# Another order of the same jobs on all five engines of a graph-network kernel

## What was changed

All five order strings are replaced; every job is still there once for each round, and no instruction of any job changes. The new lists were found by the same search from another start (the plain order of stages) with the same aim (a mix of planned end and mean finishing time). The banks of the PE jobs change with the order. The new PE list starts the first LSTM after two of the second round's U jobs and one Z (before: three U and two Z). In the last two rounds it puts LSTM steps between the jobs of the attention, and at the very end it has the O jobs in another order.

```diff
 PE_ORDER = """
...
-    U0@0 W@12 U1@3 Z0@4 U2@5 Z1@6 Y0@7 U3@0 Y1@1 Z2@2 H0@3 Z3@4 1: U0@6 0: Y3@5 Y2@7 1: U1@0 0: H1@1 1: Z0@4 Z1@2 0:
-    H2@3 P@5 H3@7 1: U2@0 0: E@61 L100@243 L101@572 1: Y0@4 0: L102@573 L103@162 1: Z2@5 U3@7 0: L200@302 L201@163
...
-    L431@2431 N0@0 3: H0@7 2: N3@5 3: H3@2 H1@4 H2@6 L102@310 L100@574 L101@263 L103@105 L201@742 2: GX3@6 GX1@1
-    GX0@0 GX2@5 3: L200@374 2: Q1@6 Q0@1 V1@5 V0@0 SC@7 3: L210@3641 L211@2507 2: AB1@4 AB0@1 MW1@6 MW0@3 3:
-    L301@507 2: O0@1 3: L300@426 2: O1@3 O2@0 O3@5 3: L311@7124 L310@6307 L321@1245 L320@6307 L401@214 N0@5 L400@630
-    N1@7 N2@1 L411@4253 L410@6024 L421@5310 L420@6235 L431@1407 OX2@3 L430@2651 NP1@4 OX1@0 GM0@7265 NP0@1 GM1 GM2
-    GX2 GX1 GX0 GX3 Q0@4 Q1@1 LG@6 SD SC V1@2 OX0@7 OX3@54 V0@1 AB1@2 AB0@6 MW0@1 MW1@2 OE0 O0 OE1 O1 OE2 O2 OE3 O3
+    U0@0 W@12 U1@3 Z0@4 U2@5 Y0@6 Z1@7 Z2@0 U3@1 Y1@2 1: U0@3 0: H0@4 Y2@5 Z3@7 H1@6 Y3@0 1: U1@1 0: P@2 H2@4 H3@5
+    E@76 1: Z0@0 0: L100@124 L102@351 L101@243 L103@567 1: Z1@1 0: L200@243 1: U2@7 0: L201@234 L210@5673 LN@4 1:
...
+    L421@5214 L420@6037 L431@2514 N1@6 L430@0372 N2@1 3: H3@6 2: N3@4 3: H1@5 2: N0@0 3: H2@3 H0@7 L102@214 L100@605
+    L101@372 L103@146 L201@057 L200@324 2: GX0@1 GX3@6 GX1@7 GX2@2 Q0@4 Q1@1 V1@6 V0@7 SC@0 3: L210@2341 L211@5760
+    2: AB1@3 AB0@2 3: L301@415 2: MW1@7 MW0@6 3: L300@032 L311@4157 2: O3@0 3: L310@6321 2: O0@5 3: L321@4706 2:
+    O1@3 3: L320@2154 2: O2@7 3: L400@063 L401@215 N0@4 L410@7630 L411@1254 N1@7 L420@6301 L421@2547 N2@6 L430@0135
+    L431@2476 GM0@1035 NP0@4 OX0@2 NP1@7 OX1@6 GM1 OX2@4 GM2 GX0 GX1 GX2 GX3 Q0@7 Q1@1 LG@0 OX3@35 SD SC V1@7 V0@1
+    AB1@7 AB0@0 MW0@1 MW1@7 OE0 OE1 O0 O1 OE3 O3 OE2 O2
 """
 ACT_ORDER = """
...
 DVE_ORDER = """
...
-    XL1 C430 NP1 S430 TP1 NP0 TP0 AP1 AP0 LP1 LP0 GX1 GX3 Q0 Q1 SCA SCB AB1 AB0 MW0 MW1 VT0 VT1 VT2 VT3 F2 F3
...
+    D420 N2 S421 R421 XL0 D421 C430 ST2 C431 S430 XL1 S431 NP0 TP0 NP1 XL2 TP1 AP0 LP0 AP1 LP1 GX1 GX3 Q0 Q1
+    SCA SCB AB1 AB0 MW0 MW1 VT0 VT1 VT2 VT3 F2 F3
 """
```

More of the change, by code:

```diff
@@ L77 @@
 PE_ORDER = """
-    U0@0 W@12 U1@3 Z0@4 U2@5 Z1@6 Y0@7 U3@0 Y1@1 Z2@2 H0@3 Z3@4 1: U0@6 0: Y3@5 Y2@7 1: U1@0 0: H1@1 1: Z0@4 Z1@2 0:
-    H2@3 P@5 H3@7 1: U2@0 0: E@61 L100@243 L101@572 1: Y0@4 0: L102@573 L103@162 1: Z2@5 U3@7 0: L200@302 L201@163
-    1: Y1@7 2: U0@6 1: Z3@1 0: LN@3 L210@0265 1: Y2@4 0: L211@2065 2: Z0@7 0: L301@304 2: U1@2 1: Y3@6 0: L300@531
-    2: Z1@0 0: L311@4253 L310@1024 2: U2@6 0: L321@5370 L320@1425 L400@370 2: U3@4 0: L401@125 L410@7302 N0@4 N1@1
-    L411@5307 L420@2650 N2@4 L421@3756 L430@0231 L431@7650 1: H2@4 H0@3 0: N3@1 1: H1@6 H3@7 2: Y0@5 Y1@0 1:
@@ L83 @@
[L83 to L87, removed]
@@ L88 @@
-    Z2@0 Z3@2 2: L201@371 1: GX2@5 GX0@4 GX1@6 GX3@7 3: Y3@2 2: L210@3417 L211@4310 L301@763 1: Q0@4 Q1@5 3: Y2@1 2:
-    L300@076 1: SC@4 2: L311@3570 1: V1@6 2: L310@3547 1: V0@2 AB0@0 AB1@6 2: L321@5724 1: MW1@3 MW0@0 2: L320@7156
-    1: O2@2 2: L401@430 L400@715 1: O1@6 O0@2 O3@4 2: L410@0371 L411@5620 L420@3175 N2@6 L421@2041 L430@3750 N1@6
-    L431@2431 N0@0 3: H0@7 2: N3@5 3: H3@2 H1@4 H2@6 L102@310 L100@574 L101@263 L103@105 L201@742 2: GX3@6 GX1@1
-    GX0@0 GX2@5 3: L200@374 2: Q1@6 Q0@1 V1@5 V0@0 SC@7 3: L210@3641 L211@2507 2: AB1@4 AB0@1 MW1@6 MW0@3 3:
@@ new lines @@
+    Y0@2 0: L211@6570 L301@345 1: U3@6 Z2@7 0: L300@032 L311@4516 1: Y1@3 0: L310@0275 1: Y2@4 0: L321@1630 1: Z3@2
+    0: L320@7546 N0@1 L400@302 L401@754 1: Y3@6 0: N1@1 2: U0@0 0: L411@2754 L410@3620 N2@7 2: Z0@1 0: L421@5463
+    L420@2057 2: U1@6 0: L431@1432 L430@0576 1: H0@1 H3@4 0: N3@3 2: Y0@2 1: H2@5 H1@0 2: U2@7 1: L100@613 2: Z2@4
+    1: L101@250 L102@761 L200@325 L103@071 2: Z1@6 0: GX0@2 GX1@5 GX3@7 GX2@1 2: U3@0 1: L201@527 2: Y2@3 0: Q0@4
+    Q1@0 1: L210@2715 2: Y1@4 1: L211@0637 L301@215 2: Z3@4 0: SC@6 3: U0@0 1: L300@371 2: Y3@5 3: Z0@2 0: V0@4 V1@6
@@ new lines @@
+    3: U1@0 1: L311@1736 0: AB0@2 AB1@4 3: Z1@0 1: L310@7153 0: MW1@6 MW0@4 1: L321@0271 0: O2@5 1: L320@3642 0:
+    O1@0 1: L401@715 0: O3@3 1: L400@462 3: U3@0 1: L411@1756 0: O0@4 1: L410@2371 3: U2@5 1: L421@6432 L420@7104
+    N1@5 N2@6 L431@3217 N0@0 L430@4523 2: H0@6 1: N3@1 2: H2@7 H3@0 H1@4 3: Y0@5 Y1@2 2: L102@361 L100@704 L101@356
+    L103@170 L201@435 3: Z2@6 2: L200@273 1: GX2@1 GX1@0 GX0@4 GX3@2 3: Z3@7 2: L210@3564 L211@1560 1: Q1@3 Q0@4
+    V0@7 2: L301@512 3: Y3@6 2: L300@043 1: SC@1 2: L311@5270 3: Y2@4 1: V1@3 2: L310@5217 1: AB1@6 AB0@0 2:
@@ new lines @@
+    L321@2513 1: MW0@7 MW1@6 2: L320@0524 1: O3@1 2: L400@367 L401@502 1: O1@4 O2@1 O0@3 2: L411@7052 L410@6407
+    L421@5214 L420@6037 L431@2514 N1@6 L430@0372 N2@1 3: H3@6 2: N3@4 3: H1@5 2: N0@0 3: H2@3 H0@7 L102@214 L100@605
+    L101@372 L103@146 L201@057 L200@324 2: GX0@1 GX3@6 GX1@7 GX2@2 Q0@4 Q1@1 V1@6 V0@7 SC@0 3: L210@2341 L211@5760
+    2: AB1@3 AB0@2 3: L301@415 2: MW1@7 MW0@6 3: L300@032 L311@4157 2: O3@0 3: L310@6321 2: O0@5 3: L321@4706 2:
+    O1@3 3: L320@2154 2: O2@7 3: L400@063 L401@215 N0@4 L410@7630 L411@1254 N1@7 L420@6301 L421@2547 N2@6 L430@0135
@@ L96 @@
+    L431@2476 GM0@1035 NP0@4 OX0@2 NP1@7 OX1@6 GM1 OX2@4 GM2 GX0 GX1 GX2 GX3 Q0@7 Q1@1 LG@0 OX3@35 SD SC V1@7 V0@1
+    AB1@7 AB0@0 MW0@1 MW1@7 OE0 OE1 O0 O1 OE3 O3 OE2 O2
 """
 ACT_ORDER = """
-    X0 CA0 CA1 CA2 CA3 X1 U0 W X2 U1 X3 Z0 1: X0 0: U2 Z1 Y0 1: X1 0: U3 Y1 LW H0 Z3 Z2 1: U0 X2 0: Y3 Y2 1: U1 X3
-    0: H1 1: Z1 0: H2 1: Z0 0: H3 1: U2 2: X0 0: i100 g100 i101 g101 o100 o101 i102 g102 o102 TC102 TC100 TC101 R100
-    o103 R101 i103 g103 R102 i200 1: U3 0: TC103 g201 R103 i201 o201 g200 o200 TC200 2: X2 0: R200 TC201 2: U0 0:
@@ L101 @@
[L101 to L125, removed]
@@ L126 @@
-    o320 g401 o401 i401 TC320 g400 TC401 R320 i400 o400 2: F3 3: TC400 g411 i411 f411 o411 TC411 g410 i410 f410 A0
-    g421 i421 f421 TC410 o410 o421 TC421 XH0 A2 f420 g420 i420 o420 XH2 i431 TC420 g431 f431 o431 A1 TC431 XH1 i430
-    g430 f430 o430 TC430 HP1 HP0 GX2 GX0 Q0 Q1 V1 SC V0 MW0 MW1 F0 F1 F3
+    X0 CA0 CA1 CA2 CA3 X1 W U0 X2 X3 U1 Z0 U2 1: X0 0: Y0 Z1 LW Y1 U3 1: X1 U0 X2 0: Z2 H0 Y2 Z3 H1 Y3 1: U1 X3 0:
+    H2 H3 i100 g100 o100 i102 g102 o102 i101 TC100 g101 TC102 R100 TC101 o101 o103 R102 R101 i200 o200 g200 i103
@@ new lines @@
+    g103 TC200 1: U2 0: TC103 R200 g201 o201 i201 R103 2: X0 0: TC201 g210 i210 f210 1: Z0 0: R201 o210 LN TC210
+    g211 R210 i211 f211 1: Y0 0: o211 i301 TC211 g301 o301 R211 TC301 1: Z1 U3 0: R301 2: X1 0: g300 i300 o300 1: Z2
+    0: TC300 g311 i311 f311 R300 o311 TC311 1: Y1 0: R311 i310 g310 f310 o310 TC310 1: Y2 0: R310 g321 i321 f321
+    o321 TC321 1: Z3 0: R321 i320 g320 f320 o320 TC320 g400 o400 R320 i401 g401 o401 i400 1: Y3 0: TC400 TC401 A0 2:
+    U0 X2 0: i411 g411 f411 o411 TC411 g410 i410 f410 o410 TC410 A1 i421 f421 2: Z0 0: g421 o421 i420 g420 f420
@@ new lines @@
+    TC421 A2 TC420 o420 2: U1 X3 0: i431 g431 f431 o431 TC431 g430 i430 f430 o430 TC430 1: H0 H3 2: Y0 1: H2 0: A3
+    1: H1 2: U2 1: i100 g100 o100 TC100 i101 g101 R100 o101 TC101 i102 o102 R101 g102 g200 o200 TC102 g103 o103 i103
+    R102 0: GX1 1: TC103 0: GX2 GX0 GX3 1: R103 i200 2: U3 Z2 1: TC200 g201 o201 R200 i201 0: Q0 2: Y2 0: Q1 3: X0
+    1: TC201 2: Z1 3: X1 1: g210 i210 f210 R201 o210 TC210 R210 2: Y1 1: g211 i211 f211 o211 TC211 g301 o301 i301
+    R211 2: Z3 1: TC301 R301 3: U0 0: SC 1: o300 g300 i300 0: V1 3: Z0 2: Y3 0: V0 3: X2 X3 U1 1: TC300 g311 i311
@@ new lines @@
+    f311 R300 o311 TC311 3: Z1 1: R311 i310 g310 f310 o310 TC310 0: MW1 MW0 1: R310 g321 i321 f321 o321 TC321 i320
+    R321 f320 g320 o320 0: F2 1: g401 TC320 i401 o401 g400 TC401 R320 i400 o400 0: F1 1: TC400 3: U3 1: g411 i411
+    f411 o411 TC411 0: F3 1: g410 i410 f410 o410 TC410 0: F0 3: U2 1: g421 i421 f421 o421 TC421 g420 i420 f420 o420
+    TC420 g431 i431 f431 o431 TC431 i430 g430 f430 o430 TC430 A0 2: H0 1: A1 A2 2: H2 1: A3 2: H3 H1 3: Y0 2: i102
+    g102 o102 i100 TC102 g100 o100 R102 i101 g101 o101 TC100 3: Y1 2: TC101 R100 g103 g201 i103 o103 R101 i201 i200
@@ new lines @@
+    g200 TC103 o200 TC200 o201 1: GX0 2: R200 TC201 3: Z2 2: R103 1: GX2 2: R201 g210 1: GX1 2: f210 i210 o210 3: Z3
+    1: GX3 2: TC210 g211 i211 f211 R210 o211 TC211 1: Q0 Q1 2: R211 g301 i301 o301 1: V0 2: TC301 i300 g300 o300
+    R301 TC300 3: Y3 2: R300 i311 g311 f311 1: SC 2: TC311 o311 3: Y2 2: g310 i310 f310 1: V1 2: o310 R311 TC310
+    g321 i321 f321 R310 o321 TC321 1: MW0 MW1 2: R321 g320 i320 f320 o320 TC320 i400 o400 R320 g401 i401 o401 g400
+    TC401 TC400 1: F3 2: g411 i411 f411 o411 TC411 g410 i410 1: F1 2: f410 o410 g421 i421 f421 TC410 1: F2 2: TC421
@@ new lines @@
+    o421 i420 g420 f420 o420 i431 TC420 f431 1: F0 2: o431 g431 i430 g430 f430 o430 TC431 TC430 A1 3: H3 2: A2 3: H1
+    2: A3 3: H2 2: A0 3: H0 i102 g102 o102 i100 TC102 g100 o100 R102 TC100 g101 i101 o101 R100 TC101 g103 i103 R101
+    o103 TC103 o201 g200 o200 2: GX0 GX3 GX1 GX2 3: R103 i201 i200 2: Q0 Q1 3: TC200 g201 2: V0 3: R200 TC201 2: V1
```

(59 more changed lines are left out.)

## The program it belongs to

```python
# layer 0: two graph convolutions, then LSTMs over windows of 1, 2, 3 and 4 tokens
h = relu(adj @ (x @ Wg0 + bg0))
h = relu(adj @ (h @ Wg1 + bg1))
for p in 1, 2, 3, 4:
    # the last state of each window of p tokens replaces h at the window's last token
    h[p-1::p] = lstm_last(Wih[p-1], Whh[p-1], bih[p-1] + bhh[p-1], windows(h, p))
x = layernorm(x + h)
# layer 1: graph attention over 256 edges, 4 heads
Xq, Xv = x @ W_lin.T, x @ W_val.T
e = a . leaky_relu(Xq[src] + Xq[dst], 0.2) + log(adj[src, dst] + 1e-8)
attn = segment_softmax(e, src)
x = layernorm(x + segment_sum(attn * Xv[dst], src) @ W_out.T)
```

## Baseline

| | before |
|---|---|
| device time, median of 3 (us) | 470.74 (470.53 to 471.32) |
| profiled execution: its own time, its span (us) | 470.97, 468.7 |
| PE busy (us, matmuls) | 447.3 (95%), 2519 |
| PE weight loads busy (us) | 386.3 (82%) |
| DVE busy (us) | 371.8 (79%) |
| ACT busy (us) | 355.6 (76%) |
| POOL busy (us) | 101.4 (22%) |
| mean granted TensorE clock (share of full) | 0.995 |

### Its profile

How to read it: one execution, slowest core, us unless ns; L and a number is a source line. 1 busy time by engine, 2 the same in 40 slices (tenths; PEclk the granted TensorE clock), 3 DMA queues, 4 the chain that set the end, 5 groups by cost and what they waited for, 6 DMA issues and landing times.

```text
span 468.7 us, 7638 instructions
## 1 busy us (share of the span) xinstructions
PE 447.3 (95%) x2519; PEld 386.3 (82%) x2519; DVE 371.8 (79%) x928; ACT 355.6 (76%) x730; POOL 101.4 (22%) x158
## 2 busy tenths in 40 slices
PE   8999999999999999999999999999989979999992
PEld 6887887799998887899998888899967669889562
DVE  2578887767885789789895999999938989799656
ACT  4383789977776997887887988788779968897323
POOL 4263232020321301103243000014440005121003
PEclk9999999999999999999999999999999999999997
DMA  7811001301002300000424000003340002210003
GB/s 229 305 46 45 24 0 46 90 2 45 2 24 67 92 1 2 0 1 24 135 69 114 22 1 2 0 2 113 92 125 33 1 1 61 75 47 1 0 0 90
DMA packets 29546, 23.77 MB, mean 51 GB/s; under 512 B 2578, under 2 KB 25620, under 8 KB 29252
## 3 DMA queue, kind: packets, MB, share of 16 engines
q1 hardware_dynamic: 28356, 20.15, 14.0%
q0 software_dynamic: 1152, 3.15, 2.3%
HBM read 15.95 MB, written 7.34 MB: 50 GB/s over the span
## 4 chain that ended last, share of the span: by engine, by line
PE 72%; DVE 13%; ACT 9%; issue 4%; DMA 2%; POOL 1%; ACTq 0%; POOLq 0%; DVEq 0%
PE ps L1070 13%; PE ps L1072 13%; PE ps L1071 13%; PE ps L1150 7%; PE ps L1146 6%; PE ps L1147 6%; ACT gates L605 4%; PE ps L1240 2%; PE ps L1099 2%; PE ps L1083 2%; DMA x_in<-x 2%; PE ps L1260 1%; PE ps L1178 1%; DVE stats L881 1%; PE ps L1090 1%
## 5 line engine op out<-in xcount | busy, mean ns | idle before, releaser
L605 ACT ACTIVATE gates<-ps,lbias 128x256 f32<-128x256 f32 (+3 forms) x312 | 161.0, 569 | 24.4 <-PE ps L1150 20.8
L1070 PE MATMUL ps<-h_t,wl_s 128*128 128x256 f32 (+3 forms) x240 | 81.3, 339 | 1.5 <-DVE h_t L942 1.4
L1071 PE MATMUL ps<-h_t,wl_s 128*128 128x256 f32 (+3 forms) x240 | 78.9, 329 | 0.0
L1072 PE MATMUL ps<-h_t,wl_s 128*128 128x256 f32 (+3 forms) x240 | 78.8, 329 | 0.0
L1146 PE MATMUL ps<-rec,wl_s 128*128 128x256 f32 (+3 forms) x192 | 59.0, 313 | 1.4 <-DVE rec L853 1.4
L1147 PE MATMUL ps<-rec,wl_s 128*128 128x256 f32 (+3 forms) x192 | 58.8, 312 | 0.0
L683 ACT ACTIVATE gates<-cell 128x512 f32<-128x512 f32 (+3 forms) x88 | 45.1, 521 | 10.7 <-DVE cell L836 9.3
L1150 PE MATMUL ps<-rec,wl_s 128*128 128x256 f32 (+3 forms) x192 | 52.7, 315 | 0.2 <-DVE rec L874 0.2
L1070 PEld LDWEIGHTS ps<-h_t,wl_s 128*128 128x128 f32 x240 | 45.5, 190 | 7.6 <-DVE h_t L942 1.9
L1072 PEld LDWEIGHTS ps<-h_t,wl_s 128*128 128x128 f32 x240 | 45.4, 189 | 3.2
L1071 PEld LDWEIGHTS ps<-h_t,wl_s 128*128 128x128 f32 x240 | 45.5, 189 | 2.9
(11 more groups left out here) (196 smaller groups left out, 1040.8 us busy)
## 6 DMA issues: line engine op xcount, KB each, us to landing
x_in<-x SPq DMA_DIRECT2D x16, 256.0 KB, 3.1
res<-x SPq DMA_DIRECT2D x16, 256.0 KB, 3.1
out<-res SPq DMA_DIRECT2D x15, 256.0 KB, 2.6
rows_d<-res SPq DMA_DIRECT2D x12, 256.0 KB, 2.6
res<-adjT SPq DMA_DIRECT2D x4, 256.0 KB, 5.6
gates<-w_ih SPq DMA_DIRECT2D x1, 1024.0 KB, 7.4
gates<-w_hh SPq DMA_DIRECT2D x1, 1024.0 KB, 9.7
res<-consts SPq DMA_DIRECT2D x1, 449.0 KB, 6.8
```

The source lines that it names most:

```text
L605: act.activation(gates[:, s, g, 0:w], gate_bank(p, t, k, i, g)[:, 0:w], ACT.Tanh if g == GG else ACT.Sigmoid, bias=lbias[:, 0, p - 1, g:g ...
L1070: mm(o, l[HI], r[HI], start=start, stop=False)
L1071: mm(o, l[HI], r[LO], start=False, stop=False)
L1072: return mm(o, l[LO], r[HI], start=False, stop=stop)
```

## Measured

The edit cost 1.4% of the run time.

| | before | after |
|---|---|---|
| device time, median (us) | 470.83 | 477.68 (476.0 to 478.22) |
| ratio to before, 95% interval | | 1.0139 (1.0127 to 1.0151) |
| span of the profiled execution (us) | 468.7 | 475.3 |
| PE busy (us) | 447.3 | 452.9 |
| mean granted TensorE clock | 0.995 | 0.978 |

A forecast was written before the change was run, and what follows sets the result against it. The prediction took PE to bound the kernel. Terms of -2.3 + 0.5 + 1.5 = -0.3 us, plus 0.5 us for rounds 0 to 2, gave 470.9 us, range 466.8 to 475.0.

The forecast's parts named there:

- the order leaves their work alone, so only PE's idle time, about 21 us, can move: Whole kernel: PE's matmuls fill 447.3 of 468.7 us and keep their length; a new order changes only idle time.
- The gain in the late stretch: Last round's LSTM beside third round's attention: covered waits ahead of MW and O save 2.3 us; Q following GX costs 0.5.
- The tail's cost: Kernel's end: O3 before O2 makes VT2 and VT3 both follow PE's last O, about 1.5 us more.
- The first three rounds: Rounds 0 to 2: old order leaves next to nothing to gain; 0.5 us added as an estimate of new small waits.
- The forecast's slow case: First three rounds: fewer U jobs and changed bank holders open waits of about 1 us each; with the tail, 474 us.

## Review

### Why the prediction was wrong

The main cause of the loss is TensorE's granted clock, which the new order lets fall. With matmuls without use put into three idle times of TensorE and every order list left as changed, the kernel took 472.76 us, 0.39% above the kernel before, instead of 477.68 us, 1.39% above: 1.00% of the time, about 4.7 us, was the clock. With, besides, two jobs of the last round's attention (on PE OX3, the residual's part of one of the last sums; on ACT the exponential) moved back to where they were, it took 471.12 us, 0.04% above and within the interval of no difference: the other 1.6 us was a longer chain to the attention weights. The prediction was no change (470.9 us, at most 475.0), though its largest single chance, 0.42, stood on slower.

**Of PE's matmuls, "the order leaves their work alone, so only PE's idle time, about 21 us, can move": the step that failed.** The same 2519 matmuls were busy for 452.9 us instead of 447.3 us, and idle time grew by 1.0 us only. Idle time was priced at its own length. Its larger price came after it: the granted clock fell to 0.50, and in the tail the spreading of the attention weights (AB, 1.22 instead of 0.74 us), five useless matmuls (2.50 instead of 1.41 us) and the output projection (MW, 3.32 instead of 2.01 us) ran wholly or mostly at half clock. From AB to the first statistics of the last norm took 8.94 us instead of 6.11, 2.8 us more. The kernel before had 18 useless matmuls there that ended 0.98 us before AB could go; the new order left their number alone and moved AB further from them, to 2.63 us. When only that hole was filled, these 6.1 us were back (6.14). When the kernel before was given 11 instead of 18 of them, it idled 2.55 us, its clock fell to 0.50 too, and it lost 1.8 us with no order changed.

The Trainium skill, TensorE: Matmul & The Clock Gate, "Part 1: The HAM clock gate", says that the gate has only two levels, half and full. This case's trace agrees: 0.50 and 1.00 are what the short stretches show, and values between stand only for stretches with a switch inside.

**The gain in the late stretch, 2.3 us less 0.5 us: right in the waits named, wrong in those they turned into.** The waits ahead of MW (1.5 us) and ahead of O (0.8 us) did go. But the LSTM step put in their place (L301) itself waited 0.7 and 0.9 us for its input, and the projection Q, moved right behind the transposes GX, waited 1.9 us instead of 0.55 us, 1.3 us more where 0.5 us was taken. In the profiled execution the clock fell behind both; the third round's scores, from 1.03 us ahead of the kernel before, came 1.37 us behind it. With the holes filled the same path from the first LSTM step of the last round to these scores took 19.5 us (345.47 to 364.96) instead of 20.8 (345.66 to 366.50), but in the kernel before it had taken 18.4 (346.69 to 365.13). So the order alone lost here too: from that first step to Q of the last round it took 93.0 us with the holes filled and 92.3 us in the kernel before, 0.7 us more where 1.8 us less was forecast.

**The tail's cost, 1.5 us from the order of the last sums: not there.** From the first statistics to the end took 11.15 us before and 11.23 us after. The kernel that took 471.12 us also kept the new order of these sums. The prediction read "the four VT jobs began as their O ended" (VT takes the statistics) from a chain in which they only followed each other on DVE, some 1.5 us apart; in the kernel after PE's last O ended at 466.37 us and the third statistics began at 467.05, by DVE's own timeline. It also took 0.74 us for a pair of matmuls, whereas 20 in a row lasted 3.94 us there, 0.2 us each, although one such record is about 0.40 us long: the length of a pipelined matmul is not its distance from the next.

**What the sum left out of the tail.** On ACT the exponential went behind both copies of V instead of between them, 0.85 us later (from 4.97 us behind the scores' start to 5.82), and on PE OX3, the residual's part of one of the last sums, went ahead of the scores, which started 3.27 us behind Q instead of 2.56, 0.71 us later. Both lie on the one chain to AB, and together they are the 1.56 us by which it grew from Q on. The table load of 1.28 us that opens the exponential waits in ACT's queue too, and so moved behind the second copy. The Trainium skill, ScalarE: Activation LUTs, "What ACT_TABLE_LOAD costs", gives about 1283 ns for the load itself, which the trace agrees with (1.28 us in both kernels); that the copy ahead of it is what delays it is from the rows here.

**The first three rounds, 0.5 us of new waits: the other way.** The last round's first LSTM step began 1.03 us earlier. So no loss came from these rounds; the late stretch then lost more than half of the gain again. With the holes filled Q of the last round started at 438.50 us, against 439.03 before.

**The forecast's slow case** (about 1 us of waits in each of the first three rounds and a dearer tail, 474 us; its terms give 473.4 us with the late stretch's gain and 475.2 us without) came nearer to the 477.68 us in time, still 3.7 us short, and not by this mechanism: those rounds came out 1.03 us earlier, and the order of the last sums cost nothing.

What stays open: why the same 1.9 us wait is followed by half clock in one execution and by full clock in another (the profile with only the tail filled had it at 1.00). So the 4.7 us, a difference of two ratios over four and six executions, carries that spread: with the holes filled three executions took 472.1 to 472.4 us and three, at a slightly lower mean clock, 473.2 to 473.4 us. The split is not sharp either. Between the profiled executions the filled holes are worth 5.5 us (span 475.3 to 469.8 us) and the two jobs moved back 1.0 us (469.8 to 468.8). The tail filled alone gave back about 2.7 us, the third round filled alone about 4.0 us, together 4.7.

### What to carry to other kernels

When a change moves work about on an engine that looks 95% busy, compare its busy time before and after and then the granted clock of short stretches, since a hole can cost as much again behind it (here 2.8 us behind one of 2.6 us). Matmuls put in to keep the clock up are sized for one distance between two jobs, so re-size them whenever the order moves either end. In a tail with one chain, look at each engine's queue for a job with slack that stands ahead of one on the chain, such as a copy ahead of an exponential.

### What was not expected of the hardware

The clock fell behind an idle time of 1.45 us in one place (ahead of AB, with the two jobs of the last round moved back and no hole filled), and did not behind 1.43 us and 1.47 us in the profile of the kernel before. Behind the 1.9 us ahead of Q it fell in one of the three profiles that have this wait, that of the kernel after, and stayed at 1.00 in the other two (only the hole ahead of AB filled, and only the two jobs moved back). By these rows the length of the hole alone does not decide.

How long the half clock lasts differs also: behind holes of about 2.6 us ahead of AB the output projection MW took 3.32 us in the kernel after, 3.34 us in the kernel before with 11 useless matmuls, and 2.50 us in the kernel whose holes were filled in the third round only (2.01 us at full clock).
